# Two-layer image kernel: the first image normalised on 128 partitions, residuals and the bias image on GpSimd

**Profiler page.** The page is one execution under the profiler, slowest core; times in us unless marked ns, Lnnn a source line. Parts: engine busy times, 40 slices in busy tenths (PEclk is TensorE's granted clock), DMA queues, the critical chain, the costliest instruction groups (busy, mean ns, idle before and its releaser), DMA issues.

```text
span 474.9 us, 18158 instructions; the slowest of 8 cores (471.6 to 474.9 us)
## 1 busy us (share of the span) xinstructions
PE 420.1 (88%) x8136; PEld 377.7 (80%) x8136; DVE 333.0 (70%) x506; ACT 282.2 (59%) x435; POOL 169.1 (36%) x163
## 2 busy tenths in 40 slices
PE   0159999989989899998899999989989999999996
PEld 0059998867779897777799999867769998777895
DVE  3588998878887866887766444677886766777443
ACT  1095975768865557886332233577885546888221
POOL 1082648225543324453111454314561112454000
PEclk9997999999999999999989999999999999999999
DMA  7965983200000668002977400000000212000022
GB/s 187 285 137 102 207 202 99 58 4 3 3 4 18 142 169 194 16 3 40 233 187 166 93 3 1 1 1 3 4 4 3 52 37 53 3 3 4 18 54 69
DMA packets 42238, 34.04 MB, mean 72 GB/s; under 512 B 33952, under 2 KB 37808, under 8 KB 42160
## 3 DMA queue, kind: packets, MB, share of 16 engines
q1 hardware_dynamic: 42160, 32.88, 29.6%
HBM read 13.01 MB, written 6.42 MB: 41 GB/s over the span
## 4 chain that ended last, share of the span: by engine, by line
PE 62%; DVE 13%; ACT 9%; POOL 6%; issue 4%; ACTq 0%; DVEq 0%
PE PS L529 11%; PE PS L657 7%; PE PS L680 7%; PE PS L589 6%; POOL R L1486 6%; ACT zr L933 5%; PE PS L642 4%; PE PS L536 4%; PE PS L614 3%; PE PS L651 3%; PE PS L541 2%; DVE R L1256 2%; PE PS L573 2%; PE PS L554 2%; DVE T L1078 2%
## 5 line engine op out<-in xcount | busy, mean ns | idle before, releaser
L1486 POOL TENSOR_TENSOR R<-zr,R 128x672 f16<-128x672 f32 x52 | 76.0, 1462 | 90.9 <-DVE R L1256 90.9
L1078 DVE TENSOR_TENSOR Y<-PS,Y 128x768 f16<-128x768 f32 x56 | 53.6, 958 | 20.6 <-ACT Y L941 20.6
L529 PE MATMUL PS<-w,xs 128*128 128x192 f16 (+2 forms) x840 | 62.3, 233 | 5.6 <-DVE w L1164 5.4
L529 PEld LDWEIGHTS PS<-w,xs 128*128 128x128 f16 x840 | 60.0, 100 | 6.4 <-issue 5.5
L954 ACT CAST I<-PS 112x896 f16<-112x896 f32 x32 | 29.0, 906 | 59.1 <-PE PS L657 59.1
L1078 DVE TENSOR_TENSOR I<-PS,I 112x896 f16<-112x896 f32 x32 | 34.9, 1091 | 39.3 <-ACT I L954 39.2
L933 ACT ACTIVATE zr<-PS,b1s 128x448 f32<-128x448 f32 x112 | 54.5, 538 | 12.2 <-PE PS L589 5.6
L589 PE MATMUL PS<-zr,m1w 64*128 64x336 f16 x672 | 58.0, 304 | 3.0 <-ACT zr L933 2.2
L1248 DVE SCALAR_TENSOR_TENSOR zr<-PS,scol,zr 128x672 f16<-128x672 f32 x56 | 51.1, 916 | 6.8 <-ACT zr L924 6.4
L657 PE MATMUL PS<-k_ihh,Y 128*128 128x112 f16 x768 | 52.5, 213 | 2.1 <-issue 2.1
L924 ACT ACTIVATE zr<-PS,scol 128x672 f16<-128x672 f32 x56 | 45.8, 821 | 12.2 <-PE PS L573 9.6
(11 more groups left out here) (138 smaller groups left out, 940.8 us busy)
## 6 DMA issues: line engine op xcount, KB each, us to landing
xc<-in_x SPq DMA_DIRECT2D x28, 224.0 KB, 4.2
out<-O SPq DMA_DIRECT2D x32, 196.0 KB, 2.6
xs<-xring SPq DMA_DIRECT2D x28, 114.0 KB, 3.4
Y<-in_x SPq DMA_DIRECT2D x14, 224.0 KB, 6.6
T<-xs SPq DMA_DIRECT2D x10, 228.0 KB, 3.8
zr<-in_cw SPq DMA_DIRECT2D x2, 864.0 KB, 8.1
xp<-xring SPq DMA_DIRECT2D x28, 57.0 KB, 2.5
T<-xring SPq DMA_DIRECT2D x12, 114.0 KB, 2.5
```

The source lines that it names most:

```text
L529: mm(o[:, lo * C:(hi + 1) * C], xsw[:, bass.ds((kk * ROWS + row) * WP + dx, LW)], w16[:, w0:w0 + (hi - lo + 1) * C], start=(row == 0 and d ...
L1078: return v.tensor_tensor(o, a, b_, op)
L1486: v.tensor_tensor(bands(slot, 1), rt[:, slot, :, :, :], bands(slot, 0), ALU.subtract).then_inc(S["r_lo"], 1)
```

**Timings so far.**

| what | value |
|---|---|
| time, median of 3 | 477.35 us |
| the profiled execution: its own time, its span | 476.67 us, 474.9 us |
| spans of the eight cores | 471.6 to 474.9 us |
| busy: PE, DVE, ACT, POOL | 420.1, 333.0, 282.2, 169.1 us |
| chain that ended last, by engine | PE 62%, DVE 13%, ACT 9%, POOL 6%, issue 4% |
| first matmul of the first bank | 35.95 us from the span's start |
| first matmul of the column stage | 83.39 us |

**Computes.**

```python
def _gn(v, G=32, eps=1e-5):          # two channels to a group
    g = v.reshape(B_, G, C_ // G, H_, W_)
    return ((g - mean) / sqrt(var + eps)).reshape(v.shape)

def conv(x, conv_w, att_w1, att_w2): # K = 4 experts, 3x3, 64 -> 64
    aw = softmax(relu(mean_hw(x) @ att_w1.T) @ att_w2.T)
    return einsum('bkohw,bk->bohw', conv2d(x, conv_w), aw)

def svt(x, w1, w2, b1, b2):
    yl, yh = dtcwt_fwd(x)            # 13 and 19 tap filters, columns then rows
    r1 = relu(xr @ w1[0] - xi @ w1[1] + b1[0]); i1 = relu(xr @ w1[1] + xi @ w1[0] + b1[1])
    r2 = r1 @ w2[0] - i1 @ w2[1] + b2[0];       i2 = r1 @ w2[1] + i1 @ w2[0] + b2[1]
    return dtcwt_inv(yl, (r2, i2))

x = x + conv(_gn(x), ...)
x = x + svt(_gn(x), w1, w2, b1, b2)
```

**Patch.** ScalarE normalises a chunk of `x0` in place on 128 partitions, which gives one block of each half, so that there are 7 such operations and not 14. A block of the lower half is then read and written with its high part on partitions 64 to 127 and its residual on 0 to 63. The residuals of blocks 3, 5, 7, 9, 11 and 13 are GpSimd's, the first of them once all the convolution weights are there and the others behind its sums of banks 0, 2, 4, 6 and 8. The six operations on the mixing weights move from before the first bank to behind the sums of banks 5, 7, 9, 10, 11 and 12. The bias image, which was a product on GpSimd before the first bank, two casts on ScalarE and one subtraction on VectorE in banks 9 to 11, is now six operations of half its width on GpSimd in the column stage. Two memsets of all of `R` become one of its padding columns.

```diff
-        AHEAD, NORM_AHEAD, BIAS_BANK, WARM = 3, 6, 9, 64
+        AHEAD, HI_AHEAD, WARM = 3, 6, 64
+        POOL_AHEAD, POOL_FIRST, WEIGHT_BANKS = 5, 3, (5, 7, 9, 10, 11, 12)
+        def by_pool(g):
+            return g >= POOL_FIRST and g % 2 == 1
+        def block_parts(g):
+            return (slice(64, 128), slice(0, 64)) if g >= NCH else (slice(0, 64), slice(64, 128))
...
@@ TensorE
             def shift_sums(nn):
+                pe.wait_ge(S["setup_chain"], N_SETUP)
+                pe.wait_ge(S["pads"], 3)
...
                 def last_row():
-                    pe.wait_ge(S["block_lo"], last_block + 1)
+                    wait_lo(pe, last_block)
...
@@ ScalarE
-            def block_norm(g):
-                f, q = g // NCH, g % NCH
-                if f:
-                    act.wait_ge(S["block_lo"], g - NCH + 1)
-                r = slice(64 * f, 64 * f + 64)
-                nc.scalar.activation(x0[0:64, q * CK:(q + 1) * CK], x0[r, q * CK:(q + 1) * CK], ACT.Identity, bias=NMR[r], scale=RS[r])\
-                    .then_inc(S["block_norm"], 1)
+            def chunk_normal(q):
+                c = slice(q * CK, (q + 1) * CK)
+                nc.scalar.activation(x0[:, c], x0[:, c], ACT.Identity, bias=NMR, scale=RS).then_inc(S["block_norm"], 1)
...
-                        if kk == BIAS_BANK:
-                            act.wait_ge(S["bias_image"], 1)
-                            copy(bias_parts, bias).then_inc(S["bias_hi"], 1)
-                        if kk == BIAS_BANK + 2:
-                            act.wait_ge(S["bias_rest"], 1)
-                            copy(bias_parts[32:64], bias[32:64]).then_inc(S["bias_lo"], 1)
...
@@ VectorE
-                    if b == 0 and kk + AHEAD < NCONV:
+                    if b == 0 and kk + AHEAD < NCONV and not by_pool(kk + AHEAD):
                         block_lo(kk + AHEAD)
...
-                    if b == 0 and kk == BIAS_BANK + 1:
-                        dve.wait_ge(S["bias_hi"], 1)
-                        tt(bias[32:64], bias[32:64], bias_parts[32:64], ALU.subtract).then_inc(S["bias_rest"], 1)
@@ GpSimd
-                v.memset(R[:, 0, :, :, :].rearrange("p b c d -> p (b c d)"), 0.0)
-                v.memset(R[:, 1, :, :, :].rearrange("p b c d -> p (b c d)"), 0.0)
-                pool.wait_ge(S["block_lo"], NCONV)
...
+            def bias_product(h):
+                n = C // EG // 2
+                c = slice(h * n, h * n + n)
+                v.tensor_tensor(bias[:, c], k["b2u"][:].unsqueeze(1).to_broadcast([64, n, H]),
+                                k["b2"][:, c].unsqueeze(2).to_broadcast([64, n, H]), ALU.mult).then_inc(S["bias_chain"], 1)
+                pool.wait_ge(S["bias_chain"], h + 1)
+            def bias_split(h):
+                n = C // EG // 2
+                c = slice(h * n, h * n + n)
+                v.tensor_copy(bias_parts[:, c], bias[:, c]).then_inc(S["bias_chain"], 1)
+                pool.wait_ge(S["bias_chain"], h + 3)
+                v.tensor_tensor(bias_parts[32:64, c], bias[32:64, c], bias_parts[32:64, c], ALU.subtract).then_inc(S["bias_lo"], 1)
+                pool.wait_ge(S["bias_lo"], h + 1)
+            def pool_lo(g):
+                q, rows, (hi, lo) = g % NCH, slice(1 + g * ROWS, 1 + (g + 1) * ROWS), block_parts(g)
+                pool.wait_ge(S["block_hi"], g + 1)
+                v.tensor_tensor(xs[lo, rows, 1:1 + W], x0[hi, q * CK:(q + 1) * CK].rearrange("p (r w) -> p r w", r=CH),
+                                xs[hi, rows, 1:1 + W], ALU.subtract).then_inc(S["block_lo_pool"], 1)
+                pool.wait_ge(S["block_lo_pool"], (g - 1) // 2)
+
+            pool.wait_ge(S["a_chain"], A_LINKS)
+            pool_lo(POOL_FIRST)
             for b in range(IMAGES):
+                weights = mixing_weights()   # the six operations of before, one at each next()
                 for kk in range(NCONV):
                     conv(b, kk, kk % 2, kk == 0)
-                    if b == 0 and kk == NCONV - 4:
+                    if b == 0 and kk + POOL_AHEAD < NCONV and by_pool(kk + POOL_AHEAD):
+                        pool.wait_ge(S["acc_done"], b * NCONV + kk + 1)
+                        pool_lo(kk + POOL_AHEAD)
+                    if b == 0 and kk in WEIGHT_BANKS:
+                        next(weights)
+                    if b == 0 and kk == NCONV - 3:
                         later_pads()
+                if b == 0:
+                    v.memset(R[:].rearrange("p s a j (b n) -> p (s a j) b n", b=NB)[:, :, :, HALF:], 0.0).then_inc(S["pads"], 1)
+                    pool.wait_ge(S["pads"], 3)
+                    for h in range(2):
+                        bias_product(h)
                 power("pow1", "g_chain", ...)
+                if b == 0:
+                    for h in range(2):
+                        bias_split(h)
                 mixing(b * UNITS, 0, ...)
```

More of the change, by code:

```diff
@@ L195, in dynconv_dtcwt_kernel @@
         xq = Tw[:, T_BAND:T_BAND + XS_SIZE]
-        bias = Tw[0:64, 0:2 * (C // EG) * H].bitcast(fp32).rearrange("p (g h) -> p g h", h=H)
         Yw = sb("Y", [128, 2 * YR * W + 2 * SPILL], fp16)
@@ L200, in dynconv_dtcwt_kernel @@
         x0 = Yw[:].bitcast(fp32)[:, 0:HALF * W]
+        bias = Yw[0:64, 0:2 * (C // EG) * H].bitcast(fp32).rearrange("p (g h) -> p g h", h=H)
         squares = Yw[0:W, SQUARES:SQUARES + 6 * ROWS * C].bitcast(fp32)
@@ L264, in dynconv_dtcwt_kernel @@
         SPLIT = NE // 2
-        names = """weights_in stats_in attention_in consts_in bst_done pads setup_chain bias_image bias_hi bias_rest bias_lo
-            bias_rows chunk_norm chunk_hi chunk_lo a_chain groups pow0 att1 logits expd
+        names = """weights_in stats_in attention_in consts_in bst_done pads setup_chain bias_chain bias_lo
+            bias_rows chunk_norm block_lo_pool chunk_hi chunk_lo a_chain groups pow0 att1 logits expd
             conv_done x1_lo sq_done acc_done x1_last x1_sum sums_done group_sums m0_diag g_chain pow1 scale_row
@@ L323, in t_image, with wait_lo @@
             return PS[0:H, bank, 0:4 * W].rearrange("p (j l w) -> p l w j", j=2, l=2)
+        def by_pool(g):
+            return g >= POOL_FIRST and g % 2 == 1
+        def block_parts(g):
+            return (slice(64, 128), slice(0, 64)) if g >= NCH else (slice(0, 64), slice(64, 128))
+        def wait_lo(engine, g):
+            if by_pool(g):
+                engine.wait_ge(S["block_lo_pool"], (g - 1) // 2)
+            else:
+                engine.wait_ge(S["block_lo"], g + 1 if g < POOL_FIRST else g // 2 + 2)
         @block.sync
@@ L348, in measure_load, with shifted @@
                 load_chunk(n, q)
-            def shifted(r0, r1, done):
+            def shifted(r0, r1, done, hi=slice(0, 64)):
                 a, b = r0 * WP, r1 * WP if r1 < H + 2 else XS_SIZE
-                sp.dma_start(xq[0:64, a:b], xsw[0:64, a:b]).then_inc(done, 16)
+                sp.dma_start(xq[0:64, a:b], xsw[hi, a:b]).then_inc(done, 16)
                 a = max(a, 1)
-                sp.dma_start(xq[64:128, a - 1:b - 1], xsw[0:64, a:b]).then_inc(done, 16)
+                sp.dma_start(xq[64:128, a - 1:b - 1], xsw[hi, a:b]).then_inc(done, 16)
             def first_stacks(j):
@@ L361, in first_stacks @@
                 n = (g1 - g0) * ROWS
-                shifted(1 + g0 * ROWS if g0 else 0, 1 + g1 * ROWS if g1 < NCONV else H + 2, xp_in[j])
+                hi = block_parts(g0)[0]
+                shifted(1 + g0 * ROWS if g0 else 0, 1 + g1 * ROWS if g1 < NCONV else H + 2, xp_in[j], hi)
                 for odd in range(2):
                     m0, r0 = g0 * (ROWS // 2) + 1 - odd, 1 + g0 * ROWS + 1 - odd
-                    sp.dma_start(xp[64 * odd:64 * odd + 64, m0:m0 + n // 2, :], xs[0:64, r0:r0 + n - 1:2, :])\
+                    sp.dma_start(xp[64 * odd:64 * odd + 64, m0:m0 + n // 2, :], xs[hi, r0:r0 + n - 1:2, :])\
                       .then_inc(xp_in[j], 16)
@@ L468, in _ @@
                 measure_load(1, 1, q)
-            sp.wait_ge(S["bias_lo"], 1)
+            sp.wait_ge(S["bias_lo"], 2)
             rows = x1w[:, 0:C * H].rearrange("p (g c h) -> p g c h", c=EG, h=H)
@@ L814, in image @@
                         first_image_bank(kk)
-                    pe.wait_ge(S["setup_chain"], N_SETUP)
                     pe.wait_ge(S["consts_in"], 16 * len(late_loads))
@@ L1012, in expo @@
                 nc.scalar.activation(EXPD, LOG, ACT.Exp, bias=NMX, accum_out=SUM).then_inc(S["expd"], 1)
-            def block_norm(g):
-                f, q = g // NCH, g % NCH
-                if f:
-                    act.wait_ge(S["block_lo"], g - NCH + 1)
-                r = slice(64 * f, 64 * f + 64)
-                nc.scalar.activation(x0[0:64, q * CK:(q + 1) * CK], x0[r, q * CK:(q + 1) * CK], ACT.Identity, bias=NMR[r], scale=RS[r])\
-                    .then_inc(S["block_norm"], 1)
+            def chunk_normal(q):
+                c = slice(q * CK, (q + 1) * CK)
```

(55 more changed lines are left out.)

**Forecast.** VectorE's chain was taken to bind before the first bank, TensorE in the banks, VectorE's evictions in the column stage. Terms -4.3 - 1.5 + 1.7 + 1.2 gave -2.9 us, so 474.5 us, range 471.2 to 478.0.

**Effect.** Change in run time: -0.24%.

The kernel after the change takes 476.62 us, the median of 20 runs, and the kernel before 477.42, also of 20. The ratio is 0.9976, with a 95% interval of 0.9965 to 0.9986. Three of the 20 executions after the change fell in a slower state of the chip that can hit any kernel (489.92 to 512.02 us), and the ratio leaves them out. By the ratio the kernel is 1.1 us faster, by the two medians 0.8, where 2.9 were forecast.

A forecast was written before the change was run, and what follows sets the result against it.

The forecast's parts named there:

- The chain to the weights: Before the first bank: with GpSimd's bias product and mixing weights gone, VectorE's last expert sum gives 2.8 us, smaller delays 1.5; gain 4.3.
- The clock of the first bank: First bank: with TensorE idle about 1 us, not 5.4, the clock may stay up; worth up to 2.0 us, 1.5 counted.
- The banks: Behind sums of banks 2, 4, 6 and 8: GpSimd's residuals delay VectorE's, up to 1.2 us each, loss 1.7 in all.
- Collisions of the kind described: In the banks: GpSimd's 1.9 us residual starts as VectorE starts its own; if first, VectorE is 1.9 late against 0.7 slack.
- The column stage: Products fit GpSimd's idle 5.94 us, but splits behind the power run beside VectorE's small operations among its evictions: loss 1.2 us.
- its slower case: Whole kernel: clock falls all the same, four collisions cost 1.2 us each, splits 3 us: 480.9 us; slower by over 0.2%: 0.14.

**Why the forecast had the right direction and too large a size.**

The kernel got faster by 1.1 us by the ratio of 0.9976 and by 0.8 by the medians (477.42 to 476.62 us), and 2.9 were forecast. The main cause of what was missing is the splitting of the bias image on GpSimd in the column stage (two casts and two subtractions), which made that stage 3.0 us longer, 20.35 us and not 17.32, where 1.2 had been reckoned. With the four operations left out of the changed kernel the stage took 17.39 us, and the kernel took 474.18 us, where on the same chip a changed kernel that still had them (and all residuals on VectorE) took 477.10. The steps, one by one:

- **The chain to the weights, forecast 4.3 us: right.** GpSimd's bias product and mixing weights were said to hold back VectorE's operations ahead of the first bank. The first bank began 4.0 us earlier. Leaving out the product alone, in the kernel before, was worth a ratio of 0.9932, and the third of VectorE's expert sums took 0.83 us there and not 3.63. The Trainium skill, in "SBUF — State Buffer", section "Who interferes with whom", says that whichever of GpSimd and a VectorE operation that needs the shared ports issues first holds them for its whole length; the trace agrees, as the sum of 3.63 us ended 0.6 us behind the product of 3.58.
- **The clock of the first bank, forecast 1.5 us: right for the high matmuls, 1.05 for the bank.** The bank was granted 1.00 and not 0.50. Its 30 high matmuls took 2.16 us and not 3.69, as means of eight cores (2.15 and not 4.00 on the profiled ones), which is the 1.5 of the forecast. But then TensorE waited 0.42 us for VectorE's paired weights, a wait that the slow matmuls had hidden, and the bank as a whole took 3.69 us and not 4.74.
- **The banks, forecast as a loss of 1.7 us: 0.9, and not for the reason alone that was given.** Collisions of the kind described are in the trace. The one that cost something: GpSimd's residual from 45.47 to 47.29 us, VectorE's own stretched from 1.09 to 2.69, and the bank after next 0.88 us late. That wait stood on three cores of the eight. Seven of the eight waited 0.5 to 1.2 us for the DMAs of the high parts, where before the change four had such waits, of 0.2 to 1.6. With all residuals put back on VectorE the banks took no less, 44.60 us, and TensorE waited for those DMAs still. What makes the DMAs late is not shown. On the profiled core the chain up to one of these waits runs from 26.6 to 36.0 us through ScalarE alone, which normalises and casts without a gap, and then through a DMA of 3.84 us; the forecast had left ScalarE out as not binding the banks:

```profile
35.12 0.84 ACT xs L1041
...
37.38 3.84 DMA xp<-xs
...
41.27 0.84 PE PS L553 x10
```

- **The column stage, forecast as a loss of 1.2 us: 3.0. This is the step that failed.** The forecast said that the splits "run beside VectorE's small operations in its full row of evictions", priced that at 1.2 us, and let it end there (its slower case put the splits at 3 us, but not by the clock). The two operations that were caught cost 1.8 us, since the subtraction takes 1.88 us and the cast of two elements waits for its end. And a consequence wasn't in the sum at all: TensorE, which stood for 0.77, 0.80 and 1.01 us within 4.3 us, was granted half its clock on all eight cores, on seven of them before the third wait was over. That cost another 1.2 us: with TensorE kept at work by matmuls of zeros at these three places the clock stayed at 1.00, and the stage took 19.14 us and not 20.35. Adding the same four operations to the kernel before made its stage 2.46 us longer, with the same fall of the clock.
- **The sum.** -4.0 - 1.05 + 0.9 + 3.0 is -1.15 us; behind the mixing another 0.3 went, which is within what one execution differs from another there (cores took 371.9 to 375.9 us for that stretch after the change, and 372.1 to 374.2 before). The forecast had used the fall of the clock as a gain where it ended, in the first bank, and hadn't asked where the change could cause a new one. The direction owes something to luck: the banks cost 0.8 us less than was reckoned, and with the full 1.7 us only some 0.3 us of gain would have been left.

What stays open: whether the residuals on GpSimd are worth anything by themselves, as no run put the two forms on one chip. An estimate from the chip with both relatives of the changed kernel leaves little: all residuals on VectorE and no splits differ there by 2.9 us, and their column stages by 2.85. Open are also what makes the DMAs of the banks late, and what share of the slowest core's time behind the mixing is chance.

**What to carry to other kernels.**

When work is moved to GpSimd, price each operation of VectorE beside its new place not by its own length but by the length of GpSimd's operation: an operation of two elements waited 1.2 us here. Look for a place where VectorE reads PSUM or has slack, and not beside a chain of small operations on SBUF that another engine waits for; no run here tried another place for the splits. And where TensorE is fed just in time, add the clock to the price of any new stall: here stalls of 0.8 to 1.0 us cost another 1.2 us by the clock.

**What the runs showed of the hardware.**

- TensorE's granted clock fell from 1.00 to 0.50 (2.4 to 1.2 GHz) though it never stood longer than 1.01 us at a time. On the profiled core it was busy for 1.74 of 3 us (88 to 91 us) and 1.03 of 2 us (91 to 93 us) ahead of the fall, and on one core the clock fell with a single wait, of 0.78 us, behind it and the next under way. Matmuls of zeros whose results nobody reads, 28 of 112x112, were enough to prevent it on eight of eight cores. The Trainium skill, in "TensorE: Matmul & The Clock Gate", Part 1, says that the gate has two levels, half and full, and is set by how busy the engine has been; the trace agrees.
- GpSimd and VectorE excluded each other where VectorE's operation had two inputs in SBUF or was a cast within SBUF. VectorE's evictions weren't touched: those of 112x448 from PSUM took 0.62 us beside GpSimd's subtraction and without it. The page "SBUF — State Buffer" of the Trainium skill, in its section on who interferes with whom and its summary of rules, names two-input operations and the modes that use two ports as those that exclude GpSimd; the trace agrees in the operations seen here.
- From the first column step to the second mixing product the work took 17.32 us on all eight cores of the kernel before and of the one without the bias product, to 0.05 us, while the banks ahead of it, in which some cores waited for DMAs, differed by 1.7 and 1.8 us between the cores of these two executions.
